# Layer 0's output kept in PSUM for layer 1, three low parts given to POOL, nine split tiles instead of eight

### Which function is being tuned?

```python
e = jnp.stack([tbl_f[ids[:, f]] for f in range(32)], axis=1)   # (2048, 32, 32) f32: B, F, D
# CIN layer i, twice with O = 128, then O = 1 (h = e at first, H = h.shape[1])
z = jnp.einsum('bhd,bmd,ohm->bod', h, x, W.reshape(O, H, F))
z = jax.nn.relu(z + b[None, :, None])
h, direct = (z[:, :half, :], z[:, half:, :])                    # 64 hidden, 64 direct
...
z = jnp.sum(jnp.concatenate(directs, axis=1), axis=-1)
h = jnp.concatenate([z, dense_ctx], axis=1)
h = jnp.maximum(h @ W_top1 + b_top1, 0.0)
h = jnp.maximum(h @ W_top2 + b_top2, 0.0)
y = h @ W_top3
```

### Which lines change?

Long steps (from the third step on) keep layer 0's hidden rows in PSUM: ACT writes the ReLU of them in place to both halves of `Z0`, and DVE reads `Z0` as the second factor of tiles 0 to 7; one more activation writes 64 partitions of `hs`, from which three DMAs make the turned copy. Tiles 0 to 7 now come before layer 0 of the next step, and 12 to 15, 8 to 11 behind it. Nine tiles of a long step are cut instead of eight, and POOL makes the low parts of the three that lie among tiles 0 to 7. Plain units of long steps are single tiles (eight buffers of one tile, before four of two). The far fields are loaded one step earlier in SyncE's order, waits and positions of the small stages are moved, and 12 instead of 3 matmuls without use stand ahead of PE's first work.

```diff
-L0_UNITS = ((0, 2, PLAIN), (FOLD, 1, CUT), (3, 2, PLAIN))
 L0_FIRST = ((0, 1, PLAIN), (1, 1, PLAIN), (3, 1, PLAIN), (4, 1, PLAIN), (FOLD, 1, PLAIN))
-L1_SHORT = ((0, 1, PLAIN), (1, 1, PLAIN), (2, 2, PLAIN), (4, 2, CUT), (6, 2, PLAIN), (14, 2, CUT),
-            (12, 2, PLAIN), (8, 2, PLAIN), (10, 2, PLAIN))
-L1_FIRST = ((0, 1, PLAIN), (1, 1, PLAIN), (2, 2, PLAIN), (8, 2, PLAIN), (10, 2, PLAIN),
-            (6, 2, PLAIN), (12, 2, PLAIN), (4, 2, CUT), (14, 2, CUT))
-L1_UNITS = ((0, 1, PLAIN), (1, 1, CUT), (2, 1, PLAIN), (3, 1, CUT),
-            (8, 1, PLAIN), (9, 1, CUT), (10, 2, PLAIN),
-            (4, 1, CUT), (5, 1, CUT), (6, 1, PLAIN), (7, 1, CUT),
-            (12, 2, PLAIN), (14, 1, CUT), (15, 1, CUT))
+L0_SHORT = ((0, 2, PLAIN), (FOLD, 1, CUT), (3, 2, PLAIN))
+L0_UNITS = ((0, 1, PLAIN), (1, 1, PLAIN), (FOLD, 1, CUT), (3, 1, PLAIN), (4, 1, PLAIN))
+L1_FIRST = ((0, 1, PLAIN), (1, 1, PLAIN), (2, 2, PLAIN), (8, 2, PLAIN), (6, 2, PLAIN),
+            (4, 2, PLAIN), (12, 2, CUT), (14, 2, PLAIN), (10, 2, CUT))
+L1_SHORT = ((0, 1, PLAIN), (1, 1, PLAIN), (2, 2, PLAIN), (4, 2, PLAIN), (12, 2, CUT), (10, 2, CUT),
+            (6, 2, PLAIN), (14, 2, PLAIN), (8, 2, PLAIN))
+L1_UNITS = ((0, 1, CUT), (1, 1, PLAIN), (2, 1, CUT), (3, 1, PLAIN), (4, 1, CUT), (5, 1, PLAIN), (6, 1, PLAIN),
+            (7, 1, PLAIN),
+            (12, 1, CUT), (13, 1, CUT), (14, 1, PLAIN), (15, 1, PLAIN),
+            (8, 1, CUT), (9, 1, CUT), (10, 1, CUT), (11, 1, CUT))
...
-    RING, NRAW, NGATH = [4, 4], 3, 4
-    BY_ACT = 3
+    RING, NRAW, NGATH = [8, 4], 3, 4
+    BY_ACT = R.index(ROWS)
+    CUTS = [q for q in range(len(SEQ)) if KIND[q] == CUT]
+    OF_POOL = [SEQ[q][0] == 1 and SEQ[q][1] >= BY_ACT and SEQ[q][2] < NX for q in CUTS]
 
     LOW_AFTER = 1
-    ACT_Z0, ACT_Z1, ACT_R, ACT_SUM = 3, 3, 6, 6
+    ACT_Z0 = 3
+    ACT_Z1 = [3, 5] + [4] * (STEPS - 2)
+    ACT_SUM = [6, 6] + [5] * (STEPS - 2)
+    ACT_R = [7, 10] + [10] * (STEPS - 2)
     CHUNKS = [rows // J for rows in R]
-    PE_G, PE_S = 2, 3
-    DVE_V, DVE_R = 5, 15
-    END_OF_SEQ = len(SEQ) + max(DVE_R, ACT_R) + 1
+    PE_G, PE_S = [3, 5] + [4] * (STEPS - 2), [5, 7] + [7] * (STEPS - 2)
+    DVE_V, DVE_R = [5, 8] + [7] * (STEPS - 2), 19
+    END_OF_SEQ = len(SEQ) + max(DVE_R, *ACT_R) + 1
...
-WARM_UP = 3
+WARM_UP = 12
...
+        def low_count(nth):
+            return low_done[OF_POOL[nth]], OF_POOL[:nth].count(OF_POOL[nth]) + 1
+        def wait_low(engine, nth):
+            engine.wait_ge(*low_count(nth))
...
-                        wait_product(sp, last_with(s - 2, NX + (NEAR - 1 if R[s - 2] < R[s] else i + 1)))
+                        over = range(NX, NX + NEAR) if R[s - 2] < R[s] else (NX + i, NX + i + 1)
+                        wait_product(sp, max(last_with(s - 2, tile) for tile in over))
...
-                if s >= 2:
-                    load_far(s)
+                if 1 <= s < STEPS - 1:
+                    load_far(s + 1)
...
-                pool.wait_ge(h_ready, 2 * (s + 1))
+                pool.wait_ge(h_source, s - BY_ACT + 1)
                 w = WIDE[s]
-                for to, first, n in ((0, TURN, P - TURN), (P - TURN, 0, TURN)):
+                for to, first, n in ((TURN, 0, H), (0, TURN, TURN), (P - TURN, 0, TURN)):
                     pool.dma_start(hs[to:to + n, s % 2, 1, 0:w], hs[first:first + n, s % 2, 0, 0:w])\
                         .then_inc(h_in[s % 2], 16)
 
+            def low_parts(s):
+                for nth, q in enumerate(CUTS):
+                    if SEQ[q][1] == s and OF_POOL[nth]:
+                        pool.wait_ge(high_done, nth + 1)
+                        place, w = nth % RING[CUT], WIDE[s]
+                        nc.gpsimd.tensor_tensor(low[:, place, 0:w], raw[:, nth % NRAW, 0:w],
+                                                high[:, place, 0:w].bitcast(f32), ALU.subtract)\
+                            .then_inc(low_done[1], 1)
...
+            gather(0)
+            gather(1)
+            pool.wait_ge(x_selected, 2)
+            gather(2)
+            pool.wait_ge(h_ready, 4)
+            gather(3)
+            for s in range(BY_ACT, STEPS):
                 turn_h(s)
+                low_parts(s)
+                if s + 2 < STEPS:
+                    gather(s + 2)
...
             def direct_layer0(s):
                 w = WIDE[s]
-                if s >= 2:
+                if s >= BY_ACT:
+                    wait_used(act, END[0][s])
                     act.wait_ge(summed, sum(CHUNKS[:s - 1]))
                 nc.scalar.activation(direct[H:O, s % 2, 0:w], Z0[H:O, 0:w], ACT.Relu,
-                                     bias=bias_sb[H:O, B_0:B_0 + 1]).then_inc(z0_free, 1)
+                                     bias=bias_sb[H:O, B_0:B_0 + 1])\
+                    .then_inc(direct_ready if s >= BY_ACT else z0_free, 1)
+            def wait_direct0(engine, s):
+                if s >= BY_ACT:
+                    engine.wait_ge(direct_ready, s - BY_ACT + 1)
+                else:
+                    engine.wait_ge(z0_free, s + 1)
+            def hidden_upper(s):
+                w = WIDE[s]
+                act.wait_ge(direct_ready, s - BY_ACT + 1)
+                nc.scalar.activation(Z0[H:O, 0:w], Z0[0:H, 0:w], ACT.Relu, bias=bias_sb[0:H, B_0:B_0 + 1])
+            def hidden_source(s):
+                w = WIDE[s]
+                wait_product(act, END[1][s - 2])
+                nc.scalar.activation(hs[0:H, s % 2, 0, 0:w], Z0[0:H, 0:w], ACT.Relu,
+                                     bias=bias_sb[0:H, B_0:B_0 + 1]).then_inc(h_source, 1)
+            def hidden_lower(s):
+                w = WIDE[s]
+                nc.scalar.activation(Z0[0:H, 0:w], Z0[0:H, 0:w], ACT.Relu, bias=bias_sb[0:H, B_0:B_0 + 1])\
+                    .then_inc(v1_ready, 1)
...
+                        at = [z0 + (k if s > BY_ACT else 0) for k in range(4)]
+                        if q == at[0]:
+                            direct_layer0(s)
+                        if q == at[1]:
+                            hidden_upper(s)
+                        if q == at[2]:
+                            hidden_source(s)
+                        if q == at[3]:
+                            hidden_lower(s)
...
-                other = hs[:, slot, t, 0:w] if layer else y[:, slot, 0:w]
+                other = y[:, slot, 0:w] if not layer else Z0[:, 0:w] if s >= BY_ACT and t == 0 else hs[:, slot, t, 0:w]
...
-                if 0 <= q - LOW_AFTER < len(SEQ) and KIND[q - LOW_AFTER] == CUT:
+                if 0 <= q - LOW_AFTER < len(SEQ) and KIND[q - LOW_AFTER] == CUT \
+                        and not OF_POOL[NTH[q - LOW_AFTER]]:
```

More of the change, by code:

```diff
@@ L70, in units_of @@
     else:
-        units = L0_UNITS if s else L0_FIRST
+        units = L0_FIRST if s == 0 else L0_SHORT if rows[s] < ROWS else L0_UNITS
     return [(layer, s, *unit) for unit in units]
@@ L218, in build @@
         h1 = plain[:, 0, 0:M1 * batch].rearrange("p (m c) -> p m c", m=M1)
-        h2 = plain[:, 0, W:W + M2 * batch].rearrange("p (m c) -> p m c", m=M2)
+        h2 = plain[:, 1, 0:M2 * batch].rearrange("p (m c) -> p m c", m=M2)
         y_out = v2[0:1, 0:batch]
@@ L257, in build @@
         high_done = sem("high_done")
-        low_done = sem("low_done")
+        low_done = [sem("low_of_dve_done"), sem("low_of_pool_done")]
         used = [sem("plain_used"), sem("cut_used")]
@@ L267, in build @@
         z0_free = sem("z0_free")
+        direct_ready = sem("direct_ready")
+        h_source = sem("h_source")
+        v1_ready = sem("v1_ready")
         z1h_ready = sem("z1h_ready")
@@ L436, in turn_h, with gather @@
             def turn_h(s):
-                pool.wait_ge(h_ready, 2 * (s + 1))
+                pool.wait_ge(h_source, s - BY_ACT + 1)
                 w = WIDE[s]
-                for to, first, n in ((0, TURN, P - TURN), (P - TURN, 0, TURN)):
+                for to, first, n in ((TURN, 0, H), (0, TURN, TURN), (P - TURN, 0, TURN)):
                     pool.dma_start(hs[to:to + n, s % 2, 1, 0:w], hs[first:first + n, s % 2, 0, 0:w])\
                         .then_inc(h_in[s % 2], 16)
-            for s in range(STEPS):
-                slot = s % NGATH
[L446 to L451, removed]
+            def low_parts(s):
[6 more added lines that the diff above has]
+                            .then_inc(low_done[1], 1)
+            def gather(s):
+                slot = s % NGATH
                 if s >= NGATH:
@@ L461, in _ @@
                         .then_inc(gathered_first if at < PACE else gathered[slot], 16)
-            for s in (STEPS - 2, STEPS - 1):
+            gather(0)
[5 more added lines that the diff above has]
+            for s in range(BY_ACT, STEPS):
                 turn_h(s)
+                low_parts(s)
+                if s + 2 < STEPS:
+                    gather(s + 2)
         @block.scalar
@@ L496, in finish_layer0 @@
                 wait_used(act, END[0][s])
-                if s >= 2:
-                    wait_product(act, END[1][s - 2])
```

(65 more changed lines are left out.)

### Where does the old version spend its time?

How to read it: one execution, slowest core, us unless ns; L and a number is a source line. 1 busy time by engine, 2 the same in 40 slices (tenths; PEclk the granted TensorE clock), 3 DMA queues, 4 the chain that set the end, 5 groups by cost and what they waited for, 6 DMA issues and landing times.

```text
span 318.5 us, 3498 instructions; the slowest of 8 cores (310.2 to 318.5 us)
## 1 busy us (share of the span) xinstructions
PE 300.7 (94%) x982; PEld 172.8 (54%) x982; DVE 277.5 (87%) x254; ACT 210.0 (66%) x717; POOL 89.1 (28%) x81
## 2 busy tenths in 40 slices
PE   0969999997999999999999999999999999989997
PEld 0644555543555655555556554565556555555476
DVE  2337998956999999999999899999999999989961
ACT  1036176676828569956995599757995599549942
POOL 4654048860004830183008600582010001000000
PEclk9969999997999999999999999999999999999999
DMA  6339492189386947493658448572857000920000
GB/s 128 106 71 254 153 308 103 56 242 327 153 310 222 269 108 231 191 270 104 182 216 217 129 119 325 119 224 56 316 189 223 0 1 0 264 67 0 1 0 2
DMA packets 16646, 49.81 MB, mean 156 GB/s; under 512 B 2977, under 2 KB 8370, under 8 KB 12914
## 3 DMA queue, kind: packets, MB, share of 16 engines
q1 hardware_dynamic: 12898, 44.45, 43.1%
q0 software_dynamic: 3008, 4.20, 6.2%
q10 hardware_dynamic: 720, 0.93, 1.3%
HBM read 43.48 MB, written 2.95 MB: 146 GB/s over the span
## 4 chain that ended last, share of the span: by engine, by line
PE 41%; DVE 23%; issue 13%; DMA 11%; ACT 9%; ACTq 1%; POOL 0%; DVEq 0%
PE Z_even L849 20%; DMA hs<-hs 9%; PE Z L849 9%; DVE raw L699 8%; DVE plain L699 7%; DVE low L708 6%; ACT hs L501 2%; PE Z_odd L849 2%; ACT direct L542 2%; PE Z_odd L954 2%; ACT high L492 2%; PE GS L941 1%; DMA wf_b<-wfb 1%; PE Z_even L892 1%; PE GS L954 1%
## 5 line engine op out<-in xcount | busy, mean ns | idle before, releaser
L492 ACT ACTIVATE high<-raw 128x1024 fp32r<-128x1024 f32 (+2 forms) x68 | 67.9, 1004 | 67.4 <-DVE raw L699 58.4
L458 POOL DMA_INDIRECT gath<-table,rows_sb x64 | 81.9, 1279 | 36.7 <-issue 16.5
L708 DVE TENSOR_TENSOR low<-raw,high 128x1024 fp32r<-128x1024 f32 x60 | 73.4, 1223 | 7.3 <-ACT high L492 7.1
L849 PE MATMUL Z_even<-plain,w_sb 128*128 128x512 f32 x152 | 71.4, 604 | 0.5 <-issue 0.5
L849 PE MATMUL Z<-plain,w_sb 128*128 128x512 f32 x128 | 60.2, 612 | 2.9 <-DVE plain L699 2.9
L699 DVE TENSOR_TENSOR plain<-xs,hs 128x1024 f32<-128x1024 f32 (+2 forms) x38 | 51.3, 1360 | 6.5 <-ACT hs L501 3.8
L849 PE MATMUL Z_odd<-plain,w_sb 128*128 128x512 f32 x120 | 55.1, 592 | 0.0
L542 ACT ACTIVATE direct<-direct 128x32 f32<-128x32 f32 x224 | 48.3, 217 | 0.7
L441 POOL DMA_DIRECT2D hs<-hs x12 | 6.5, 543 | 141.6 <-ACT hs L501 141.6
L699 DVE TENSOR_TENSOR raw<-xh,hs 128x1024 f32<-128x1024 f32 x37 | 44.5, 1221 | 0.0
L849 PEld LDWEIGHTS Z_even<-plain,w_sb 128*128 128x128 f32 x152 | 28.9, 192 | 27.4 <-issue 24.9
(11 more groups left out here) (90 smaller groups left out, 289.0 us busy)
## 6 DMA issues: line engine op xcount, KB each, us to landing
xs<-fields_scratch SPq DMA_DIRECT2D x14, 1024.0 KB, 10.1
xh<-fields_scratch SPq DMA_DIRECT2D x14, 1024.0 KB, 7.8
y<-fields_scratch SPq DMA_DIRECT2D x7, 512.0 KB, 6.0
xf<-fields_scratch SPq DMA_DIRECT2D x7, 512.0 KB, 9.1
fields_scratch<-gath SPq DMA_DIRECT2D x21, 128.0 KB, 2.0
hs<-hs POOLq DMA_DIRECT2D x6, 384.0 KB
gath<-table,rows_sb POOLq DMA_INDIRECT x64
w_sb<-w SPq DMA_DIRECT2D x1, 1024.0 KB
```

The costliest lines, as they stand in the source:

```text
L458: nc.gpsimd.indirect_dma_start(gath[:, slot, g * D:(g + 1) * D], None, table, bass.IndirectOffsetOnAxis(rows_sb[:, at:at + 1], 0))\
L492: nc.scalar.activation(to, src, ACT.Copy).then_inc(high_done, 1)
L708: nc.vector.tensor_tensor(low[:, place, 0:w], raw[:, of, 0:w], high[:, place, 0:w].bitcast(f32), ALU.subtract).then_inc(low_done, 1)
L849: last = nc.tensor.matmul(Z[:, cols], weights, features[:, cols], start=(at + k == 0), stop=end and k == len(passes) - 1)
```

### What were the times without the change?

| | |
|---|---|
| time, median of 3 (lowest to highest) | 318.79 us (317.12 to 318.80) |
| profiled execution: time / span of its slowest core | 320.33 us / 318.5 us |
| spans of cores 0 to 7 | 311.2, 317.6, 312.1, 318.5, 313.7, 310.5, 310.2, 312.8 us |
| busy of the slowest core (3) | PE 300.7 (94%), DVE 277.5 (87%), ACT 210.0 (66%), POOL 89.1 (28%) |
| granted TensorE clock at 8 to 20 us / 20 to 30 us | core 3: 0.92 / 0.76; cores 0, 1, 2, 4, 5, 6, 7: 1.00 / 1.00 |
| from 134 to 276 us, core 3 | PE busy 141.3, DVE 139.6, ACT 105.6 of 142 us |
| from 66 to 78 us, core 3 | PE busy 10.0, DVE 7.9, ACT 10.7 of 12 us |
| start of layer 0's hidden activation in the chain that ended last | step 3: 131.09 us, step 7: 267.50 us |
| the chain, by engine | PE 41%, DVE 23%, issue 13%, DMA 11% (hs<-hs 9%), ACT 9% |

### What was predicted before the run?

It took PE alone to bound the long steps, at about 33.3 us. The slowest core went from 318.8 us by -5.5, -3, +7.7 and -5 to about 313; it predicted 312 us, range 305 to 319 us.

### What happened to the run time?

The kernel now needs 3.5% more time.

The changed kernel takes 330.1 us (median of 4 runs, 328.6 to 334.0), against 318.8 us (317.1 to 319.1) for the kernel before on the same chip: 3.5% slower, ratio 1.0351 with a 95% interval of 1.0295 to 1.0408. In some executions the cores of one die show a lower granted clock and take longer; such executions are left out of all ratios and of the times under "The experiments".

The account below looks back on a forecast made before the run.

Parts of the forecast that it names:

- DVE then has room and PE alone sets the step: Long steps: with two low parts fewer on DVE, PE's work sets about 33.3 us, 0.8 us less per long step.
- The cut tiles: Long steps: one plain tile turned into a cut one takes 0.33 us less of PE.
- POOL's low parts: Long steps: three low parts go to POOL; even at 3 us each they fit beside eight products.
- The turned copy by DMA: Hidden rows of long steps: the copy, 9% of the chain, has a whole half step to land.
- The warm-up, 7.7 us against the change,: Kernel start: nine more warm-up matmuls, 18 records of 0.43 us, put about 7.7 us ahead of the first useful work.
- The full clock on the slowest core: Early stretches of core 3, clock 0.92 and 0.76 before: full warmth should return some 4 to 5 us.
- Behind the short steps: DVE's 3.56 us wait for hidden rows after the short steps: fewer activations there should give back 3 us.
- The way in which it could end slower: Nothing of the warm-up absorbed and near fields 1 us late in each step: about 322 us; slower given 0.11.

### Why was the prediction wrong?

**What the loss is.** The kernel got 3.5% slower because each long step grew from 33.85 to 35.81 us, and it grew because the new order ties the engines in two loops of nearly equal length. In the first, PE's end of layer 0 (the products of two fields for the next step, done inside this one) releases ACT, ACT makes the direct rows and a copy in PSUM before it comes to the high part of tile 8, DVE can only then run its four cut tiles in a row and tile 0, and PE needs tile 0's low part to go on: 14.4 us, in which PE has 12.6 us of passes, and 21.3 us of PE back to the next end of layer 0. In the second, PE's sums for layer 2 release ACT, which stood 2.6 us for them with the high part of layer 0's folded tile behind, and DVE waits for that and then works through to tile 0; it is 0.5 us shorter. The first loop set the changed kernel's step. With the sums and PE's small product G ahead of them moved, which opens the second alone, the step took 36.05 us; with ACT's four activations of layer 0 one place later, so that the upper copy stands behind tile 8's high part, 35.34 us; with all of it, 34.85 us and 322.1 us (ratio 1.0131). With one cut tile less, which shortens both loops by one DVE operation, a step took 35.0 us and the kernel 323.7 us (1.0222), although PE then has more to do.

**The step that failed: "DVE then has room and PE alone sets the step."** The prediction added up the work of each engine and took the larger sum, 33.3 us. The sums were about right: DVE's operations of a step come to 31.5 us (35.7 less 4.2 of waits), and PE, with 1.8 us of visible waits, to some 33.9. That a step lasts as long as the larger sum was wrong: it took 35.8 us, because both engines stood in it for results handed round the first loop. In the kernel before it came out nearly so: DVE's work of about 33.4 us (24 operations 1.14 us apart, and 6 us of layer 0 and small ones) against a step of 33.85 us. After the change DVE's room was real and couldn't be used: 4.2 us of standing per step, at places where an engine that runs its operations in order waits for a result that another one has not come to yet. The trace before already had the parts of this: ACT's order of high parts and activations, and PE waiting 0.61 us for DVE at the sums. It should have been asked, for each wait on PE's end of layer 0 and on its sums, what stands behind it in the same queue.

The Trainium skill says of this, in "PSUM — Partial Sum Buffer", section "Engine vs sequencer instructions", that the queues of ScalarE, VectorE and GpSimd are strict FIFO. The trace agrees: in the run with G and the sums moved, tile 8's product was done at 203.3 us, but its high part began at 205.95 us, behind an activation that had waited 3.0 us for PE.

**The cut tiles.** The prediction took the ninth cut tile as 0.33 us saved on PE for one low part on DVE. In place, four cut tiles stand in a row at the end of a step, where DVE needs 2.27 us for each and PE 1.38; making one of them plain gave back 0.8 us per step in the median and 1.1 us on the four cores without late fields. A cut tile at that place lies in both loops; what one costs elsewhere, no run shows.

**POOL's low parts.** Their price, left open as at most 3 us, is 2.38 us, and with them back on DVE the kernel took 327.9 us (1.0355), the same. That they do no harm was right for the kernel as changed; that the relief of DVE would be worth something wasn't, until the loops were loosened: there the step is 34.85 us with them and 35.3 us without, though the intervals of the two kernels' times overlap. The Trainium skill, "GPSIMD Engine Reference", section "Engine selection", calls GpSimd about two times slower than VectorE for elementwise operations with two inputs; the trace agrees, 2.38 against 1.22 us. In its "Key points" it warns of contention with VectorE instructions that read two SBUF inputs. The trace agrees: where G stood earlier, a product with both factors in SBUF overlapped POOL's low part by 1.11 us and took 2.19 us, against 1.22 alone, while beside products with one factor in PSUM neither was slower (2.40 us for POOL's low part and 1.21 for the product). The changed kernel has no such overlap.

**The turned copy by DMA** was rightly seen as gone from the path: no wait for it is left in the trace of core 3, and it was 9% of the chain. What replaced it is the chain of four activations through ACT's order.

**The warm-up, 7.7 us against the change,** was mis-sized by a misreading. The edit that changes its number also changes what it is: the prediction and the diff ahead of it left out these lines.

```diff
-                    nc.tensor.matmul(S[:, :], wf_b[:, 0, :], w0_b[:, :, :].rearrange("p t o -> p (t o)"),
+                    nc.tensor.matmul(S[:, 0:2 * P], ring_sb[:, 0:P], ring_sb[:, 0:2 * P],
...
-            pe.wait_ge(w0_in, 16 * 4)
+            pe.wait_ge(ring_in, 16)
```

The twelve matmuls are of 256 columns and not 512, and start at 3.79 us behind an earlier load instead of at 7.53. The first useful matmul comes at 11.35 us, where it came at 12.01 before. The warm-up costs nothing.

**The full clock on the slowest core, "should return some 4 to 5 us".** The longer warm-up was to keep PE's clock up in the first 30 us. Little of it came. PE still stood 3.1 us for DVE's first product on core 3, and the granted clock was 0.93 from 8 to 20 us and 0.91 from 20 to 30 (0.92 and 0.76 before); on core 1, at 1.00 in both before, it was now 0.90 and 0.78. By the folded tile of the second step core 3 was 1.4 us ahead of the kernel before (38.4 against 39.8 us) and core 1 was 3.7 us behind (39.6 against 35.9).

**Behind the short steps, "should give back 3 us".** It didn't show. At the first long step DVE waited 4.19 us for the hidden rows, where it had waited 3.56: all four activations of ACT (64.34 to 68.79 us) now stand ahead of the first product, which reads the last one's rows. The first tile is cut besides, so PE, which had not waited there, stood 1.82 and 1.22 us for its high and low parts, and from 74 to 84 us the granted clock was 0.71 (0.83 before), so more than half of that stretch ran at 1.2 GHz. From the third step's folded tile to the fourth's core 3 took 32.4 us, 0.8 more than before.

**The way in which it could end slower** named near fields that arrive late. They do in one step (waits of 1.2 to 1.65 us near 156 us on three cores), but core 3 waited for them once, 0.57 us, ahead of the long steps, and its steps were 35.7 us all the same. That was the smaller part.

What stays open: with both loops loosened the kernel is still 1.3% behind (1.0036 to 1.0226), its least disturbed steps at 34.5 us against 33.84. The trace of that run says why: the first loop still sets the step, with 13.2 us from PE's end of layer 0 to tile 0's low part where it had been 14.4, and PE waits 0.69 us at its end. No run took that away, nor the waits for near fields, and none moved the sums without G beside ACT's activations.

### What carries over to other kernels?

Where engines run in order and hand work round in a ring, the time of a step can be the longest loop through them, as here, and not the largest sum of work. Before moving an operation, follow each result once round to the same result of the next step, with all that stands ahead of it in every queue; two engines that both wait in the same step are the sign. And an edit that opens one of two nearly equal loops shows nothing alone: here edits that alone moved the step by -0.5 to +0.2 us took 1.0 us off it together.

### What did the runs show of the hardware?

- PE's clock fell after short standing in otherwise full work. After a wait of 1.92 us the granted clock was 0.58 over the next 3.45 us (paired passes 0.85 to 1.0 us apart instead of 0.46); the mean clock of the cores of that run, with ACT's chain two places later, was 0.965 to 0.979, of the changed kernel's 0.984 to 0.995, which is part of why it took 338.8 us. After waits of 0.4 to 0.8 us in the changed kernel it stayed at 1.00 (core 3, 164 to 236 us).
- DVE multiplies 128x1024 f32 in 1.21 us with one factor in PSUM, and in 1.22 us with both in SBUF.
- POOL's subtraction of 128x1024 took 2.35 to 2.40 us, whether DVE worked beside it or stood.
- A product of DVE with both factors in SBUF grew by nearly as much as it overlapped such a subtraction: it took 1.22 us alone, 2.19 us with 1.11 us of overlap (G, sums and chain moved, core 0) and 1.44 us with 0.36 us (G and sums moved, core 2). Products with one factor in PSUM didn't grow.
